# A decoder layer's set-up and first group: the decay table built without a mask, GpSimd's work at other places

**Trace summary.** How to read it: one execution, slowest core, us unless ns; L and a number is a source line. 1 busy time by engine, 2 the same in 40 slices (tenths; PEclk the granted TensorE clock), 3 DMA queues, 4 the chain that set the end, 5 groups by cost and what they waited for, 6 DMA issues and landing times.

```text
span 617.7 us, 15901 instructions
## 1 busy us (share of the span) xinstructions
PE 591.4 (96%) x6488; PEld 479.7 (78%) x6488; DVE 404.3 (65%) x841; ACT 279.4 (45%) x637; POOL 335.0 (54%) x451
## 2 busy tenths in 40 slices
PE   7997898999999999999999999999999999999997
PEld 6544555645889999755889999864798999899997
DVE  5997896899745666879654666869762565752221
ACT  3876243222336566342335666251435656343332
POOL 7567110337446667614455766515364666619776
PEclk8999999999999999999999999999999999999999
DMA  8941000001121121011121112002021112115320
GB/s 192 341 128 36 0 2 2 2 19 54 37 77 35 46 65 45 14 29 59 28 84 30 43 55 59 21 18 71 14 54 38 41 45 61 31 52 126 88 56 18
DMA packets 41906, 34.18 MB, mean 55 GB/s; under 512 B 9917, under 2 KB 41286, under 8 KB 41834
## 3 DMA queue, kind: packets, MB, share of 16 engines
q1 hardware_dynamic: 39930, 31.34, 18.7%
q10 hardware_dynamic: 1904, 1.84, 0.9%
HBM read 30.98 MB, written 2.17 MB: 54 GB/s over the span
## 4 chain that ended last, share of the span: by engine, by line
PE 62%; DVE 19%; POOL 6%; issue 6%; ACT 5%; DMA 1%; ACTq 0%; POOLq 0%; DVEq 0%
DVE A L1630 8%; PE bank L1071 8%; PE bank L1072 7%; PE bank L1073 7%; PE bank L1067 7%; PE bank L1110 4%; PE bank L1111 4%; PE bank L1269 4%; PE bank L1113 3%; PE bank L1196 2%; PE bank L1064 2%; POOL hb L646 2%; PE bank L1350 2%; PE bank L1183 2%; PE bank L1320 2%
## 5 line engine op out<-in xcount | busy, mean ns | idle before, releaser
L633 POOL TENSOR_TENSOR hT<-hb,hT 128x256 fp32r<-128x256 f32 (+1 forms) x102 | 78.3, 768 | 71.7 <-ACT hT L816 71.7
L646 POOL TENSOR_TENSOR hb<-hb,cwb 128x256 f32<-128x256 f32 (+1 forms) x102 | 76.9, 754 | 53.3 <-DVE hb L1605 52.9
L1605 DVE TENSOR_TENSOR hb<-hb,bank 128x256 f32<-128x256 f32 (+1 forms) x102 | 42.7, 418 | 95.7 <-ACT hb L826 95.7
L816 ACT ACTIVATE hT<-hb 128x256 fp32r<-128x256 f32 (+1 forms) x102 | 42.4, 416 | 119.2 <-POOL hb L646 112.0
L1071 PE MATMUL bank<-xTf,wGh 128*128 128x256 f32 x272 | 82.5, 303 | 0.0
L1630 DVE TENSOR_TENSOR A<-bank,decay 128x512 f32<-128x512 f32 x128 | 77.3, 682 | 3.9 <-PE bank L1183 3.8
L1073 PE MATMUL bank<-xTf,wGl 128*128 128x256 f32 x272 | 75.9, 279 | 0.0
L1072 PE MATMUL bank<-xTf,wGh 128*128 128x256 f32 x272 | 75.9, 279 | 0.0
L1072 PE MATMUL bank<-xTf,wUh 128*128 128x256 f32 x256 | 71.5, 279 | 0.0
L1071 PE MATMUL bank<-xTf,wUh 128*128 128x256 f32 x256 | 71.5, 279 | 0.0
L1073 PE MATMUL bank<-xTf,wUl 128*128 128x256 f32 x256 | 71.3, 279 | 0.0
(11 more groups left out here) (235 smaller groups left out, 1405.8 us busy)
## 6 DMA issues: line engine op xcount, KB each, us to landing
cwb<-cw_rows SPq DMA_DIRECT2D x54, 128.0 KB, 2.9
A<-cw_rows SPq DMA_DIRECT2D x18, 128.0 KB, 4.0
A<-in_x SPq DMA_DIRECT2D x4, 512.0 KB, 4.4
res<-in_x SPq DMA_DIRECT2D x4, 512.0 KB, 4.3
out_x<-res SPq DMA_DIRECT2D x8, 256.0 KB, 2.7
rawG<-in_L_ffn_w_gate SPq DMA_DIRECT2D x2, 704.0 KB, 6.4
rawU<-in_L_ffn_w_up SPq DMA_DIRECT2D x2, 704.0 KB, 6.8
cwb<-cw_rows SPq DMA_DIRECT2D x12, 112.0 KB, 2.6
```

Of the source, the lines that this page charges most:

```text
L633: pool.tensor_tensor(low, hb[hr, c % 2, :], hT[hr, c % 2, 0, :].bitcast(F32), ALU.subtract).then_inc(h_lo, 1)
L646: pool.tensor_tensor(hb[hr, c % 2, :], hb[hr, c % 2, :], cwb[hr, c % CWS, :], ALU.mult).then_inc(h_scaled, 1)
L816: act.activation(hT[hidden(n), c % 2, 0, :], hb[hidden(n), c % 2, :], ACT.Copy).then_inc(h_hi, 1)
L1605: tt(h, h, up_part(PS[5 + c % 2], n), ALU.mult).then_inc(gu_used, 1)
```

**Starting point.**

- time, median of 3 runs: 619.74 us (619.07 to 621.54)
- the profiled execution's own time: 619.4 us
- its span in the trace: 617.7 us
- PE busy: 591.4 us (96%)
- DVE busy: 404.3 us (65%)
- POOL busy: 335.0 us (54%)
- ACT busy: 279.4 us (45%)
- granted TensorE clock, mean: 0.997
- chain that ended last: PE 62%, DVE 19%, POOL 6%, issue 6%, ACT 5%

**Reference program.**

```python
def time_mixing(x, ...):                     # 32 heads of 8 channels
    xx = pad(x, 1 token)[:, :T] - x          # difference to the token before
    r, k, v, g = (x + xx * maa) @ W.T + b    # one maa, W and b for each; g through silu
    w = exp(-exp(time_decay))                # one value for each head
    diff = t[:, None] - t[None, :]
    pw = w ** maximum(diff - 1, 0)
    Wm = where(diff > 0, pw, where(diff == 0, u, 0.0))
    y = (r @ k * Wm) @ v                     # causal; state carried in chunks
    y = (group_norm(y) * ln_g + ln_b) * g
    return y @ Wo.T + bo

x = x + time_mixing(layernorm(x))
x = x + cross_attention(layernorm(x), ctx)   # 16 heads, causal softmax
x = x + experts(layernorm(x))                # 8 experts, 2 taken, and a shared one
```

**Modification.** The distance table is built with the opposite sign and holds -1e23 where the key is not earlier than the query, so that exp(td * dist) is zero there with a positive bounded td; the two passes of GpSimd over the table (`decay_cut_half`) go. VectorE takes the first layer norm's statistics ahead of bounding td. TensorE turns the first norm ahead of the fourth weight, with fewer idle products there, before the projections, and in group 0's scores and maxima. GpSimd makes half of the head selectors, and the `rev` columns, later; adds the two halves of the diagonal one receptance later each; splits two low parts after the residual's bias instead of three before it; leaves the values' memsets until the norm steps are done and the selecting columns until the second norm is applied. The banks of the scores come in another order in group 0. VectorE applies group 1's first norm after the maxima.

```diff
@@ pool
-            pool.iota(dist, pattern=[[1, P]], base=-1, channel_multiplier=-1,
+            pool.iota(dist, pattern=[[-1, P]], base=1, channel_multiplier=1,
                       allow_small_or_imprecise_dtypes=True).then_inc(dist_made, 1)
             pool.wait_ge(dist_made, 1)
-            pool.tensor_scalar(dist, dist, 0.0, None, ALU.max).then_inc(dist_made, 1)
+            pool.affine_select(out=dist, in_=dist, compare_op=ALU.is_ge, fill=-1.0e23, base=-1,
+                               pattern=[[1, P]], channel_multiplier=-1).then_inc(dist_made, 1)
...
-            for b in range(GB):
+            def heads_of(b):
...
+            pool.wait_ge(xm_ready, 2)
+            heads_of(0)
+            heads_of(1)
...
-            def decay_cut_half(n):
-                hs = slice(n * H // 2, (n + 1) * H // 2)
-                pool.wait_ge(decay_exp, n + 1)
-                pool.affine_select(out=decay[:, hs, :], in_=decay[:, hs, :], compare_op=ALU.is_gt, fill=0.0, base=0,
-                                   pattern=[[0, H // 2], [1, P]], channel_multiplier=-1).then_inc(decay_cut, 1)
-
             def diagonal(n):
                 hs = slice(H // 2 + n * H // 4, H // 2 + (n + 1) * H // 4)
-                pool.wait_ge(decay_cut, 2)
+                pool.wait_ge(decay_exp, 2)
...
-            decay_cut_half(0)
             receptance(0, 0)
             receptance(0, 1)
-            decay_cut_half(1)
+            pool.wait_ge(rbd_ready, 2)
+            heads_of(2)
+            heads_of(3)
+            for n in range(E):
+                made(pool.memset(rev[:, n:n + 1], float(E - n)))
...
-                    if g == 0 and u == 2:
+                    if g == 0 and u == 3:
                         diagonal(0)
-                    elif g == 0 and u == 3:
+                    elif g == 0 and u == 4:
                         diagonal(1)
...
                 if g == 0:
-                    for n in range(3):
-                        split_low(n)
                     pool.wait_ge(edge_in, 48)
                 pool.wait_ge(xres_in, g * 16 + 16)
                 pool.tensor_tensor(res[:, g % 2], res[:, g % 2], boB[:].unsqueeze(1).to_broadcast([P, GB, C]), ALU.add).then_inc(xbo_ready, 1)
+                if g == 0:
+                    for n in range(2):
+                        split_low(n)
+                    pool.wait_ge(gn_step, GN_STEPS)
                 point(g, "n0")
...
-                    selecting_columns()
                 point(g, "n1")
                 point(g, "n2")
                 layer_rstd(1, g)
+                if g == 0:
+                    pool.wait_ge(xn_ready[1], GB)
+                    selecting_columns()
@@ act
             take_weight(1, wA[:, 1])
-            take_weight(3, wA[:, 3])
...
             mixed_input(0)
+            take_weight(3, wA[:, 3])
             take_weight(W_O, wO[:])
             take_weight(W_Q, wQh[:])
-            take_weight(W_OUT, wX[:])
             decay_powers(0)
             take_rk(0, 0)
+            take_weight(W_OUT, wX[:])
             take_rk(0, 1)
@@ pe
-            for n in range(W_EARLY):
+            for n in range(W_EARLY - 1):
                 turn_weight(n)
-            idle_product(5, 7, True)
             turn_norm(0, 0, tokx, 2)
-            for n in range(W_EARLY, W_KV):
+            for n in range(W_EARLY - 1, W_KV):
                 turn_weight(n)
-            idle_product(5, 4, True)
+            idle_product(3, 4, True)
             project(0, 0)
...
                         if n >= 7:
-                            if n == 7 and g == 0:
-                                idle_product(6, 4)
                             pe.wait_ge(pt_ready, g * 32 + n - 6)
...
-                        elif n == 3 and g != 1:
+                        elif n == 3 and g >= 2:
                             pe.wait_ge(g_ready, g * 2 + 2)
+                        elif n == 4 and g == 0:
+                            pe.wait_ge(w_taken, taken_by_act(W_KV))
+                        elif n == 5 and g == 0:
+                            pe.wait_ge(w_taken, taken_by_act(W_RT))
+                        elif n == 6 and g == 0:
+                            pe.wait_ge(g_ready, 2)
...
-                    if u == 0 and g == 0:
-                        idle_product(4, 4)
                     pe.wait_ge(vpad_ready, g * 8 + u + 1)
...
                 def turn_maxima(b):
                     if g == 0:
                         pe.wait_ge(max_ready, b + 1)
-                        idle_product(3, score_base(g, b) + 1)
+                        for i in (1, 2, 3):
+                            later_queries_only(score_base(g, b) + i)
...
                 def key_scores(b):
-                    if g == 0:
-                        for i in (1, 2, 3):
-                            later_queries_only(score_base(g, b) + i)
                     pe.wait_ge(nmT_ready, g * 4 + b + 1)
                     if g == 0:
                         later_queries_only(score_base(g, b))
+                        if b == 0:
+                            pe.wait_ge(fence_made, FENCES)
...
                 if g == 0:
-                    pe.wait_ge(fence_made, FENCES)
                     query_scores(0)
@@ dve
-            dve.wait_ge(td_exp, 1)
-            ts(td, td, 1.0e30, -1.0, ALU.min, ALU.mult).then_inc(td_neg, 1)
             dve.wait_ge(x_in, 16)
             layer_stats(0, 0, tokx)
+            dve.wait_ge(td_exp, 1)
+            ts(td, td, 1.0e14, 1.0e-20, ALU.min, ALU.max).then_inc(td_bound, 1)
...
-                    if g == 0 and i == 0 and u % 4 == 0:
-                        dve.wait_ge(*((decay_low, H // 2) if u == 0 else (decay_high, 2)))
+                    if g == 0 and u == 0 and i == 0:
+                        dve.wait_ge(decay_low, H // 2)
+                    elif g == 0 and u == 4 and i % 2 == 0:
+                        dve.wait_ge(decay_high, i // 2 + 1)
...
                     attended(0)
-                    layer_apply(0, 1, tokx, tokx)
                     attended(1)
                     maxima(2)
                     maxima(3)
+                    layer_apply(0, 1, tokx, tokx)
```

More of the change, by code:

```diff
@@ L217, in decoder_layer @@
         td_exp = sem("td_exp")
-        td_neg = sem("td_neg")
+        td_bound = sem("td_bound")
         decay_exp = sem("decay_exp")
-        decay_cut = sem("decay_cut")
         decay_low = sem("decay_low")
@@ L332, in decoder_layer, with score_bank @@
         W_EARLY = 4
-        SCORE_BANKS = [0, 1, 3, 2, 5, 6, 7]
+        def score_bank(g, n):
+            return ([0, 1, 3, 2, 5, 6, 7] if g else [0, 1, 3, 5, 6, 7, 2])[n % 7]
         def taken_by_act(n):
@@ L423, in decoder_layer @@
         LOW_AT = dict(n5=(1, 2, 3), x0a=(0,))
-        LOW_POOL_AT = dict(n5=(3,))
+        LOW_POOL_AT = dict(n5=(2, 3))
         DOWN_PIECES = [(j, min(j + 2, FB - 1)) for j in range(0, FB - 1, 2)] + [(FB - 1, FB)]
@@ L553, in _ @@
                 made(pool.memset(onesp[:, w, XD * w:XD * w + XD], 1.0))
-            for n in range(E):
-                made(pool.memset(rev[:, n:n + 1], float(E - n)))
             def layer_rstd(s, g):
@@ L591, in _ @@
                                             pattern=[[sign * P, KC], [sign, P]], channel_multiplier=-sign * N))
-            assert done[0] == CONSTS, done[0]
+            pool.wait_ge(xm_ready, 2)
+            heads_of(0)
+            heads_of(1)
             def fenced(ins):
@@ L610, in selecting_columns @@
                                             pattern=[[-1, XH]], channel_multiplier=1))
-            def decay_cut_half(n):
-                hs = slice(n * H // 2, (n + 1) * H // 2)
-                pool.wait_ge(decay_exp, n + 1)
-                pool.affine_select(out=decay[:, hs, :], in_=decay[:, hs, :], compare_op=ALU.is_gt, fill=0.0, base=0,
-                                   pattern=[[0, H // 2], [1, P]], channel_multiplier=-1).then_inc(decay_cut, 1)
             def diagonal(n):
                 hs = slice(H // 2 + n * H // 4, H // 2 + (n + 1) * H // 4)
-                pool.wait_ge(decay_cut, 2)
+                pool.wait_ge(decay_exp, 2)
                 pool.wait_ge(bonus_made, n + 1)
                 pool.tensor_tensor(decay[:, hs, :], decay[:, hs, :], bonus[:, n * H // 4:(n + 1) * H // 4, :], ALU.add).then_inc(decay_high, 1)
-            decay_cut_half(0)
             receptance(0, 0)
             receptance(0, 1)
-            decay_cut_half(1)
+            pool.wait_ge(rbd_ready, 2)
[3 more added lines that the diff above has]
+                made(pool.memset(rev[:, n:n + 1], float(E - n)))
+            assert done[0] == CONSTS, done[0]
             def low_part(f, n):
@@ L665, in point @@
                     for n in LOW_POOL_AT.get(name, ()):
-                        if name == "n5":
-                            pool.wait_ge(xn_ready[1], GB)
                         split_low(n)
@@ L854, in decay_powers @@
                 if n == 0:
-                    act.wait_ge(td_neg, 1)
+                    act.wait_ge(td_bound, 1)
```

(20 more changed lines are left out.)

**Predicted.** TensorE is busy 96% of the span, but VectorE, GpSimd and ScalarE set the order in the first 110 us. Gains 2.8 + 0.35 + 1.2 + 1.8 - 0.3 = 5.9 us, 0.5 off: 614.3 us, 611.8 to 617.2.

**Outcome.** Change in run time: -0.32%.

| | before | after |
|---|---|---|
| time, median of 16 runs each | 619.93 us (619.07 to 621.81) | 618.01 us (616.81 to 619.97) |
| ratio, 95% interval | | 0.9968 (0.9958 to 0.9978) |
| the profiled execution's own time | 619.4 us | 619.97 us |
| its span | 617.7 us | 618.2 us |
| DVE busy | 404.3 us | 400.5 us |

A forecast was written before the change was run, and what follows sets the result against it.

The forecast's parts named there:

- The selecting columns at their new place cost 0.3 us: Cross attention: the selecting columns now run beside the low parts of the weights, which gives 0.3 us back.
- Set-up, 2.8 us: Before the weighing: mixes and diagonal additions without GpSimd's masks, and an earlier first projection; 2.8 of 4.8 us taken.
- The hole in the weighing, 0.35 us: Weighing: its 32 products keep 0.61 us each; only the hole of 0.35 us goes.
- Norm steps, 1.2 us: Norm steps: the shift took 0.99 us beside GpSimd's work, 0.24 one group later; a gain of 1.2 us taken.
- The apply of the first norm, 1.0 us: Cross attention: the norm's second apply, 1.05 us and more, leaves the path between two attended parts; 1.0 us gained.
- Three idle products replaced, 0.8 us: Cross attention: three idle products, 0.75 us, give way to work that stood behind them; 0.8 us gained.
- The way to the other side: Projections: with fewer idle products TensorE's clock may stay low, 16 products take some 7 us more, ending near 621 us.
- The 0.5 us set off for waits elsewhere: Whole sum: some of the 5.9 us gained will wait elsewhere, so 0.5 us is taken off.

The follow-up runs named there:

- the two other traced variants: The changed kernel with the three idle products before each turning of the maxima back, 617.69 us; the changed kernel with the set-up's idle products back, 616.61 us.
- the four other traces: The changed kernel with low parts later, 613.95 us; maxima's idle products back, 617.69; both edits, 614.00; set-up's idle products back, 616.61.
- three more variants: The changed kernel with the maxima's idle products back, 617.69 us; with those and the low parts later, 614.00; with the set-up's idle products back, 616.61.

**Why the prediction was wrong.**

The forecast was 614.3 us, 5.4 us less than the 619.74 known of the kernel before; the changed kernel took 618.01 us against 619.93. The sum had six terms: one failed, one was mis-sized, four were right.

- **The selecting columns at their new place cost 0.3 us: this step failed, and what it left out is the main cause.** The prediction looked only at what the moved columns would do beside the low parts of the weights on VectorE. They did nothing to those: the two long differences took 3.15 us in both kernels. But they took 6.12 us where they had taken 2.61, and held up the work behind them on GpSimd: a low part of the weights that started at 72.60 us in before, and a second one, which had run at 52.11 us and which the change had moved behind it without a term for it in the sum. The two started at 78.37 us, just ahead of the cast and the difference of the first maxima. VectorE's two small steps took 1.13 and 1.49 us instead of 0.20 and 0.22, TensorE waited, and its clock then stood at the lower level from 84 to 86 us. From the first maxima to the first attended part the kernel took 13.4 us instead of 10.3. With nothing but those two low parts moved to the place of the third batch of the cross attention, the kernel took 613.95 us (ratio to before 0.9909, 0.9893 to 0.9924), the clock did not fall, and the stretch took 10.2 us. That is 5.6 us under the 619.54 of before beside it, where the changed kernel itself had stood 1.9 us under its own. That the late low parts cost the time is so shown by a run. That the columns made them late is read from the timeline, where GpSimd ran almost without a gap from 69.52 us to the end of the low parts at 81.39; without the columns they would have started near 69.5 us, an estimate, and been done some 6 us ahead of the cast.
- **How the loss splits.** The stretch is 3.2 us longer than with the low parts moved, 13.4 against 10.2. On the chain of waits TensorE turns the first maxima 5.03 us after their reduction starts (76.50 to 81.53), against 3.17 (75.32 to 78.49): 1.9 us, less than the 2.2 by which the two steps grew (1.13 + 1.49 - 0.20 - 0.23), since TensorE's three masks had covered a part of them. The other 1.3 us come behind that, with TensorE at the lower clock: 32 products took 1.28 us of the chain instead of 0.99, and three masks 1.46 us instead of 0.82. None of this is a matter of one execution: in the two other traced variants with the low parts at their place the two steps took 1.12 and 1.48 us, and the mean granted clock was 0.994 or less in 14 of the 16 runs of the changed kernel, 0.996 or more in the four with the low parts moved.
- **What stays over.** The two gains differ by 3.7 us, 0.5 more than this stretch. The changed kernel's profiled run, its slowest, lost 1.7 us more in the weighing than the four other traces and 1.5 us in and behind a second fall of the clock near 542 us. How many of its other runs hold such a loss was not traced.
- **Set-up, 2.8 us: right.** 2.93 us in the profile of the changed kernel, 2.4 with the low parts moved, 2.7 to 3.0 in the traces of three more variants. Without the masks of the decay table, the two mixes took 1.42 us and the twelve additions 3.23, as two such mixes and three such additions alone had said.
- **The hole in the weighing, 0.35 us: right in all traces but one.** With the low parts moved the lead grew by 0.4 us from the start to the end of the weighing. In the profiled execution of the changed kernel TensorE stopped for 1.37 us within a batch of products that no semaphore holds, and VectorE idled 1.72 us. None of the four other traces of these variants has that stop. What causes it stays open, and so does its share in the median.
- **Norm steps, 1.2 us: right.** The lead grew by 1.45 us (1.62 to 3.07); the shift took 0.23 us.
- **The apply of the first norm, 1.0 us: right.** The lead grew by 1.03 us from the first to the third attended part.
- **Three idle products replaced, 0.8 us: mis-sized.** With the low parts moved, putting the idle products back gave 614.00 us against 613.95, and without them the lead over the kernel before grew by only 0.1 us from the first maxima to the first attended part. After the second maxima TensorE no longer ended the wait: in the kernel with the low parts moved it stood behind two of ScalarE's exponentials. Its chain of waits:

```profile
78.49 0.07 PE bank L1334
...
79.64 0.99 PE bank L1352 x32
80.63 1.06 ACT A L936 x2
81.70 0.18 ACT nmT L927
...
81.92 0.39 PE bank L1326
```

- **The way to the other side**, a clock that stays low into the first projections, did not come: their 16 products took 7.13 us in both kernels. It came near: in the trace with the low parts moved the clock was at 0.55 and 0.59 from 10 to 14 us, the weights' last 16 turnings took 3.08 us instead of the changed kernel's 2.12, and the first projection started at 14.83 us instead of 14.17. That is why the set-up gained 2.4 us there and not 2.9. The fall that cost the changed kernel its gain came 70 us later, when TensorE waited for VectorE.

The four right terms were forecast as 5.35 us together; in the kernel with the low parts moved they measured 2.4 + 0.4 + 1.45 + 1.0 = 5.3 us, of the 5.6 us that it gained. The 0.5 us set off for waits elsewhere was not needed there. So the forecast of 614.3 us lies close to the 613.95 of that kernel in part by luck, as 0.7 us too much for the idle products stands against the 0.8 us set off for columns and waits.

VectorE's slowed steps have a pattern. Each of them takes both its inputs from SBUF or is a cast from SBUF to SBUF, and each ended just after one of GpSimd's two instructions did. The first of the two, from the timeline of GpSimd in the changed kernel:

```profile
78.37 1.53 POOL L653 TENSOR_TENSOR wUl<-rawU,wUh 128x640 fp32r<-128x640 f32 x1
```

It ends at 79.90 us and the cast at 79.95 (78.82 + 1.13); the second ends at 81.39 us and the difference at 81.47 (79.98 + 1.49). The reductions (2.29 us) and the weighing (0.60 us each), which read a PSUM bank, took no longer beside GpSimd's work. The Trainium skill, "SBUF — State Buffer", section "Who interferes with whom", says that VectorE and GpSimd share one pair of SBUF ports, that "Whoever issues first gets the shared pair for the whole instruction", and that on trn2 a `tensor_reduce` never contends. The trace agrees with it: the cast of 0.20 us took 1.13, up to the end of the low part that had begun before it, and the reductions stayed at 2.29. By that rule the order of GpSimd's queue beside each small step of VectorE is what has to be read, and not the load of either engine.

**What to carry to other kernels.**

When work is moved on an engine that has slack, follow the work behind it in the same queue to where it now lands, and price it by the small steps on the critical path that it meets there: an operation of 0.2 us can wait for the whole of a 1.5 us one. A wait on TensorE may be paid twice, as its clock can fall behind it: here 1.9 us of waiting brought 1.3 us more at the lower clock. And a single profile may hold events of its own, here a stop of 1.4 us and a late fall of the clock with 1.5 us lost in and behind it: a second trace of the same stretch tells.

**What the runs showed of the hardware.**

- The blocking goes both ways. Of the eight selects of 128x16 on GpSimd the first three, beside VectorE's differences of some 1.5 us each, took 1.34 to 1.39 us; the five from 76.7 us on, with VectorE reducing a PSUM bank, took 0.20 each. Together that is 6.12 us, against 2.61 us beside the short norm steps. The first and the last:

```profile
72.16 1.34 POOL L613 TENSOR_SCALAR_AFFINE_SELECT selc<-selc 128x16 bf16<-128x16 bf16 x1
...
78.09 0.20 POOL L613 TENSOR_SCALAR_AFFINE_SELECT selc<-selc 128x16 bf16<-128x16 bf16 x1
```

- TensorE stopped for 1.37 us within a batch of products, once in five traces, with no semaphore to wait for.
- A wait of 1.86 us on TensorE, from 79.67 to 81.53 us, was followed by a granted clock of 0.50 from 84 to 86 us, although it was busy for 1.87 of the 2 us between 82 and 84.
